# A layer of attention and mixture-of-experts on eight cores: a gather ring of 20 buffers, a weight chunk loaded earlier, and row-sum inverses on ScalarE

## The chip, the cores and the metric

The kernel runs on all 8 cores of one Trainium2 chip (trn2); the cores exchange nothing. The metric is the device time of one execution on the slowest core, in microseconds. Engines are named as the profile names them: PE (TensorE), DVE (VectorE), ACT (ScalarE), POOL (GpSimd) and SP (SyncE, which here issues DMAs).

## What is computed

One transformer layer on x of 4 x 4096 x 1024, 16 heads of 64, then a mixture of 8 experts of which each row uses 2:

```
L_q = exterior(x_bigram @ W1_q, x_bigram @ W2_q)      # 6 numbers per head, normalised
JL_k = exterior(x @ W1_k, x @ W2_k) @ J6.T
attn = softmax(causal(L_q . JL_k * 6 ** -0.5)); v = x @ W_v + b_v
x = layernorm(x + (attn @ v) @ W_o + b_o)
scores = softmax(x @ w_router); w, e = top_2(scores); w /= sum(w)
y = sum over the 2 experts of w * ((silu(x @ w_gate[e]) * (x @ w_up[e])) @ w_down[e])
x = layernorm(x + y)
```

## The kernel before

Each core takes half of the query rows of one batch element, 16 tiles of 128 rows, against all 32 key tiles, and then sends those 2048 rows through the experts. The program has two blocks; nothing of the second starts before every engine has finished the first.

**Attention** (`phase_ab`). Queries go in four groups g of 4 tiles (512 rows). For each group there are 8 pairs P of heads (`P = 8 * g + p`, so 32 pairs), and for each pair a loop over key tiles of 5, 13, 21 or 29 steps (`SG_STEPS`), 544 steps in all. One step n is: PE computes scores of two heads into `pS` (L530); ACT takes the exponential of 128x1024 into one of five `PT` buffers (L662); DVE multiplies by the causal mask in the last 5 steps of a pair (L700); PE accumulates `pAV` (L549, probabilities times V) and `pSum` (L554, probabilities times ones, the row sums). PE runs the scores three steps ahead of `attend` (`LAG = 3`), and the first `attend` of a pair comes one step later still, so that the step behind a pair's end has none. `pAV` and `pSum` exist once, so the first `attend` of the next pair waits (`av_free`) until DVE has copied them out.

That copying is `read_out(P, step)` on DVE. Step 0 copies `pAV` to `avs` (L707) and `pSum` to `ss` (L708). Steps 1 to 4 take the reciprocal of a quarter of `ss` each (L712). Step 5 multiplies the two into `attnT` (L719), which the output projection reads. Steps 0 to 5 come 0, 3, 3, 4, 4, 4 iterations after the pair's end for P under 8, and 0, 3, 4, 5, 6, 7 after it for the others.

All engines run the same list of iterations `it`, and each does its own part of an iteration in a fixed order. Between the steps stand side tasks from the table `TASKS`, which a planner (`_plan`) fills ahead of time: projections of the next group's K, Q and V, the output projection `wo` of the last group, the normalisation and routing of its rows (`rs`, `nm`, `th`, `tl`, `rt`, `ch`, `rk`) and the scatter of finished rows to the expert-sorted array `xdisp` (`sd`, POOL). They share two PSUM banks `side`, which DVE empties in turn. After the last pair (P = 31) the last group's projection and routing run alone.

POOL loads the first chunk of gate and up weights (`WB0`, 8 DMAs of 512 KB) behind the last V projection, at L492.

**Experts** (`phase_d`). The 2048 rows, two visits each, are sorted by expert into `NI = 39` items of 128 slots. DVE first clears the four gather buffers `xg` (L1258), then works out the plan from the counts (L1261 to L1298): `idx`, the row each slot fetches. A slot without a row gets an index beyond the array, so that the gather leaves its buffer as it was. POOL gathers item by item into `xg[i % 4]` (L1042). For item i from 4 on it waits until PE has transposed item i - 4 (`row_t`) and DVE has taken its last columns (`metad`). Behind item 7 POOL issues the load of the second weight chunk, `load_gu(1)`, 8 DMAs of 512 KB into `WB[1]` (L1022).

Weights come in 11 chunks c of the hidden width; for each chunk PE goes over 10 quads j of 4 items (the last has 3). An item is 8 matmuls of 128x256 (L1122). In chunk 0 the rows must first be turned: `turn_rows(i)` makes 8 transposes into `pX[i % 2]` (L1132), and DVE (even i, L1305) or ACT (odd i, L1206) copies them to `XT`. PE turns the four items of quad j + 1 in one piece, then multiplies quad j:

```
if j < NQUAD - 1:
    for it in range(quad_items(j + 1)):
        turn_rows(4 * j + 4 + it)
te.wait_ge(xt_v, ...); te.wait_ge(xt_s, ...)
```

After each quad ACT applies silu (L1202), DVE multiplies (L1237), PE transposes the product (L1140), DVE copies it (L1247), and SP spills it to HBM for the first seven chunks. After chunk 10 come the down projection (four column parts, 156 items) and the last normalisation.

## Time and profile before

| | us |
|---|---|
| median of 3 runs (lowest, highest) | 1860.3 (1852.53, 1862.01) |
| the profiled execution | 1854.89 |
| its span on core 5, the slowest (cores 1820.9 to 1853.3) | 1853.3 |
| PE busy in the span | 1453.6 (78%) |
| DVE busy | 766.2 (41%) |
| ACT busy | 714.1 (39%) |
| POOL busy | 422.4 (23%) |
| DMA moved | 167.19 MB, mean 90 GB/s |

The span is what lies between the first and the last instruction of a core; the execution is 1.6 us longer. Busy shares are means over stages with different limits, so the table says only that no engine is full throughout. PEclk and "granted clock" are TensorE's clock as a share of full speed (1.00 is 2.4 GHz, 0.50 is 1.2 GHz). The trace read here is that of core 5 unless a row names another.

### The profile page before, as it was taken

The page shows a single profiled execution, that of the slowest core. Times are in us where ns is not written, and L with a number is a line of the kernel's source. Part 1 is how long each engine was busy: PE and PEld are TensorE (multiplying, and loading weights), DVE is VectorE, ACT ScalarE, POOL GpSimd, SP SyncE. Part 2 cuts the span into 40 slices and gives each one's busy share as a digit, 9 for nine tenths or more (in the row PEclk, how much of TensorE's full clock was granted, in tenths as well). Part 3 has the DMA queues.
Part 4 walks back from the last instruction along what each step waited for, and adds up shares of the span by engine and source line. Part 5 has one row for each costly group of instructions (what it writes and reads, how often), then busy time and mean ns, then how long its engine had stood idle before and what let it go on. Part 6 is the DMA issues. An engine that isn't in the chain of part 4 may idle for free. (4 is left out here: it accounts for less than half of the span.)

```text
span 1853.3 us, 34842 instructions; the slowest of 8 cores (1820.9 to 1853.3 us)
## 1 busy us (share of the span) xinstructions
PE 1453.6 (78%) x11602; PEld 846.7 (46%) x11602; DVE 766.2 (41%) x1826; ACT 714.1 (39%) x928; POOL 422.4 (23%) x488
## 2 busy tenths in 40 slices
PE   1786787699779999899961267999999998788870
PEld 1332232233223333233221256888789996566550
DVE  0567668765664535632264323222223320000164
ACT  0032443467447687699910122111111112222224
POOL 1110012201210002200012333100001005778650
PEclk9998788999889999999975578999999999999995
DMA  9522012311111051100001553888866779776567
GB/s 184 79 40 31 12 30 58 75 18 30 52 52 24 1 92 47 58 13 1 1 25 57 103 139 80 150 145 144 153 129 116 129 131 229 165 140 119 128 178 249
DMA packets 93576, 167.19 MB, mean 90 GB/s; under 512 B 13606, under 2 KB 58542, under 8 KB 93280
## 3 DMA queue, kind: packets, MB, share of 16 engines
q0 software_dynamic: 43072, 112.24, 33.1%
q1 hardware_dynamic: 50336, 52.73, 9.7%
q8 instruction: 103, 1.69, 0.4%
q14 instruction: 65, 0.53, 0.1%
HBM read 215.29 MB, written 40.21 MB: 138 GB/s over the span
## 5 line engine op out<-in xcount | busy, mean ns | idle before, releaser
L662 ACT ACTIVATE PT<-pS 128x1024 bf16<-128x1024 f32 x544 | 523.3, 1053 | 280.1 <-PE pS L530 277.5
L1122 PE MATMUL pGU<-W,XT 128*128 x4524 | 553.4, 277 | 55.5 <-issue 53.6
L1122 PEld LDWEIGHTS pGU<-W,XT 128*128 128x128 bf16 x4524 | 433.9, 99 | 151.4 <-issue 96.2
L549 PE MATMUL pAV<-PT,Vs 128*64 128x512 bf16 (+3 forms) x1280 | 233.0, 385 | 66.0 <-DVE ss L708 47.9
L530 PE MATMUL pS<-QZ,KT 64*128 64x512 bf16 (+3 forms) x1280 | 219.2, 361 | 22.5 <-ACT PT L662 17.0
L554 PE MATMUL pSum<-PT,ones 128*64 128x512 bf16 (+3 forms) x1280 | 222.6, 367 | 0.0
L1202 ACT ACTIVATE sG<-pGU 128x512 bf16<-128x512 f32 x110 | 64.5, 586 | 357.6 <-PE pGU L1122 353.5
L1065 POOL DMA_INDIRECT ybuf<-ys,dest x156 | 156.2, 1001 | 80.0 <-ACT ys L1217 45.3
L590 PE MATMUL side<-wv_sb,xT 128*128 128x512 bf16 x512 | 141.0, 415 | 29.1 <-DVE kk L844 21.5
L530 PEld LDWEIGHTS pS<-QZ,KT 64*128 64x128 bf16 x1280 | 60.6, 94 | 219.6 <-issue 213.6
L1237 DVE TENSOR_TENSOR hN<-sG,pGU 128x512 bf16<-128x512 bf16 x110 | 74.2, 675 | 207.1 <-ACT sG L1202 199.4
L549 PEld LDWEIGHTS pAV<-PT,Vs 128*64 128x64 bf16 x1280 | 66.3, 110 | 192.6 <-issue 190.6
L1217 ACT ACTIVATE ys<-pGU,wslot 128x256 bf16<-128x256 f32 x156 | 69.6, 473 | 201.0 <-PE pGU L1122 164.0
L712 DVE RECIPROCAL ss<-ss 128x128 f32<-128x128 f32 x128 | 122.0, 953 | 10.8 <-issue 0.8
L482 POOL TENSOR_TENSOR xlo<-xy,xsc 128x1024 bf16<-128x1024 f32 x16 | 34.3, 2143 | 385.2 <-DVE xsc L784 385.2
L700 DVE TENSOR_TENSOR PT<-PT,masks_sb 128x512 bf16<-128x512 bf16 (+1 forms) x160 | 64.2, 401 | 135.3 <-ACT PT L662 120.8
L1022 POOL DMA_DIRECT2D W<-w_gu x80 | 42.5, 571 | 279.7 <-PE pGU L1122 278.8
L1329 DVE TENSOR_TENSOR cl<-cl,ch 128x768 bf16<-128x768 bf16 x16 | 8.9, 558 | 226.6 <-DMA ch<-ybuf 223.0
L590 PEld LDWEIGHTS side<-wv_sb,xT 128*128 128x128 bf16 x512 | 46.2, 104 | 110.5 <-issue 77.9
L607 PE MATMUL side<-wo_sb,attnT 128*128 128x512 bf16 x256 | 73.2, 421 | 17.2 <-DVE attnT L719 6.5
L554 PEld LDWEIGHTS pSum<-PT,ones 128*64 128x64 bf16 x1280 | 73.2, 115 | 7.9 <-issue 2.2
L851 DVE TENSOR_TENSOR Vs<-side,bvb 128x512 bf16<-128x512 f32 x64 | 44.3, 692 | 77.6 <-PE side L590 73.5
(178 smaller groups left out, 1235.7 us busy)
## 6 DMA issues: line engine op xcount, KB each, us to landing
W<-w_gu POOLq DMA_DIRECT2D x88, 512.0 KB, 17.7
W<-w_dn POOLq DMA_DIRECT2D x32, 512.0 KB
xT<-x_t POOLq DMA_DIRECT2D x32, 256.0 KB, 3.9
xy<-xq SPq DMA_DIRECT2D x16, 512.0 KB, 4.2
out_q<-og SPq DMA_DIRECT2D x16, 512.0 KB, 3.2
hsp<-hT SPq DMA_DIRECT2D x63, 128.0 KB
XT<-hsp SPq DMA_DIRECT2D x9, 896.0 KB, 30.7
xP<-xp_t POOLq DMA_DIRECT2D x16, 256.0 KB, 3.8
```

Source lines behind the costliest of these rows:

```text
L530: ins = te.matmul(pS[n % 2][:, 512 * i + po:512 * i + po + w], KT[r, kc * 128:(kc + 1) * 128], q[r, qo:qo + w], start=True, stop=True)
L549: ins = te.matmul(pAV[64 * i:64 * i + 64, qo:qo + w], V[:, kc, p + 8 * i, :], PT[n % NP][:, 512 * i + po:512 * i + po + w], start=(s == 0) ...
L554: ins = te.matmul(pSum[64 * i:64 * i + 64, qo:qo + w], ones[:], PT[n % NP][:, 512 * i + po:512 * i + po + w], start=(s == 0), stop=lastone ...
L590: ins = te.matmul(side_ps[b][:], xT[t % NX][:, dc, :], wv_sb[:, dc, nh * 512:(nh + 1) * 512], start=(dc == 0), stop=(dc == 7))
L607: ins = te.matmul(side_ps[b][:], attnT[(8 * (qt // 4) + p) % 10][:, c:c + 128], wo_sb[:, p, nh * 512:(nh + 1) * 512], start=(p == 0), stop ...
L662: s.activation(PT[n % NP][:], pS[n % 2][:], AF.Exp, bias=0.0, scale=SCALE).then_inc(expd, 1)
L712: v.reciprocal(ss[:, c], ss[:, c])
L1065: g.indirect_dma_start(ybuf_h[q], bass.IndirectOffsetOnAxis(ap=dest[:, i:i + 1], axis=0), ys[m % NY][:], None, bounds_check=visits, oob_is ...
L1122: return te.add_instruction(mybir.InstMatmult(name=nc.get_next_instruction_name(), start_tensor_calc=first, stop_tensor_calc=final, tile_s ...
L1202: s.activation(sG[n % 2][:, 0:k, :], pGU[n % 2][:, 0:k, 0:128], AF.Silu).then_inc(silu, 1)
L1217: s.activation(ys[m % NY][:], pGU[(m % 4) // 2][:, 2 * (m % 2), :], AF.Copy, scale=wslot[:, m % NI:m % NI + 1]).then_inc(y_sb, 1)
L1237: v.tensor_tensor(hN[n % 2][:, 0:k, :], sG[n % 2][:, 0:k, :], pGU[n % 2][:, 0:k, 128:256], ALU.mult)
```

## The change

**Row sums.** For the pairs P under `PLOG = 24` (the first three groups) DVE no longer copies `pSum` nor takes reciprocals. ACT reads `pSum` with a logarithm, which frees the bank (semaphore `logs`), and one iteration later takes exp(-log) of `ss` in place (`inverse`). The next pair's first `attend` on PE waits for `av_free`, now given after the copy of `pAV`, and for `logs`. DVE's product for `attnT` moves to two iterations after step 0 and waits for `inverse`. Pairs 24 to 31 stay as they were.

**Weights.** `WB1` is the region of `WB[1]`, which holds V of the first 16 key tiles during attention. POOL now loads the second chunk into it inside attention, when pair 31 has done its step 15.

**Gathers.** `NXG = 20` buffers take the place of 4, so the first 20 gathers wait only for the plan. `load_gu(1)` is gone from behind item 7. On PE the turning of item 4j + 4 + it stands behind the matmuls of item 4j + it, and each item waits for its own copy. The buffers are no longer cleared: a slot without a row now fetches row 0 of its expert (`xrow` is multiplied by 0), and only items past the last expert still have an index out of bounds.

```
+                if it == PRE + pair_first(31) + 17 + LAG:
+                    gq.wait_ge(av, freed(pair_first(31) + 15))
+                    for e in range(NE):
+                        gq.dma_start(out=WB1[:, e, :], in_=wgu_h[1][:, e, :]).then_inc(w_in[1], 16)
...
                 if s == 0 and P:
                     te.wait_ge(av_free, P)
+                    te.wait_ge(logs, min(P, PLOG))
...
+            ends = {PRE + pair_first(P) + SG_STEPS[P // 8] - 1: P for P in range(PLOG)}
             s.wait_ge(setup, 1)
             for it in range(LAST_ITER):
                 n = it - PRE
+                P = ends.get(it - LAG - 1)
+                if P is not None:
+                    if P:
+                        s.wait_ge(attn_done, P)
+                    s.wait_ge(av, pair_first(P) + SG_STEPS[P // 8])
+                    s.activation(ss[:], pSum[:], AF.Ln).then_inc(logs, 1)
+                P = ends.get(it - LAG - 2)
+                if P is not None:
+                    s.drain()
+                    s.activation(ss[:], ss[:], AF.Exp, bias=0.0, scale=-1.0).then_inc(inverse, 1)
...
-                    v.tensor_copy(avs[:], pAV[:])
-                    v.tensor_copy(ss[:], pSum[:]).then_inc(av_free, 1)
+                    if P < PLOG:
+                        v.tensor_copy(avs[:], pAV[:]).then_inc(av_free, 1)
+                    else:
+                        v.tensor_copy(avs[:], pAV[:])
+                        v.tensor_copy(ss[:], pSum[:]).then_inc(av_free, 1)
+                elif step < 5 and P < PLOG:
+                    return
...
+                    if P < PLOG:
+                        v.wait_ge(inverse, P + 1)
                     v.tensor_tensor(attnT[P % 10][:], avs[:], ss[:], ALU.mult).then_inc(attn_done, 1)
...
-                    for after in ((0, 3, 3, 4, 4, 4)[step], (0, 3, 4, 5, 6, 7)[step]):
+                    for after in ((0, 0, 0, 0, 0, 2)[step], (0, 3, 4, 5, 6, 7)[step]):
...
-            g.wait_ge(zeroed, 1)
             for i in range(NI):
-                if i >= 4:
-                    g.wait_ge(row_t, i - 3)
-                    g.wait_ge(metad, i - 3)
+                if i >= NXG:
+                    g.wait_ge(row_t, i - NXG + 1)
+                    g.wait_ge(metad, i - NXG + 1)
...
-                if i == 7:
-                    load_gu(1)
...
-                    if c == 0:
-                        if j < NQUAD - 1:
-                            for it in range(quad_items(j + 1)):
-                                turn_rows(4 * j + 4 + it)
-                        te.wait_ge(xt_v, (4 * j + quad_items(j) + 1) // 2)
-                        te.wait_ge(xt_s, (4 * j + quad_items(j)) // 2)
                     if n >= 2:
                         te.wait_ge(hid, n - 1)
                     for it in range(quad_items(j)):
+                        if c == 0:
+                            if it % 2 == 0:
+                                te.wait_ge(xt_v, 2 * j + it // 2 + 1)
+                            else:
+                                te.wait_ge(xt_s, 2 * j + it // 2 + 1)
...
+                        if c == 0 and 4 * j + 4 + it < NI:
+                            turn_rows(4 * j + 4 + it)
...
-            for k in range(4):
-                v.memset(xg[k][:], 0.0)
-            v.drain().then_inc(zeroed, 1)
...
-            v.scalar_tensor_tensor(idx[:], inv[:], 65536.0, xrow[:], ALU.mult, ALU.add)
+            v.tensor_tensor(xrow[:], rk[:], xrow[:], ALU.mult)
+            v.drain()
+            v.scalar_tensor_tensor(idx[:], ei[:], 2048.0, xrow[:], ALU.mult, ALU.add)
```

DVE between the copies of pair 0 and those of pair 1, before (`avs` and `ss` are the copied sums, `PT` the probabilities, `side` the side tasks' banks; the line numbers are those of each kernel):

```order
L700 TENSOR_TENSOR PT4_64<-PT4_64,masks_sb_100 128x4x128
L726 TENSOR_SCALAR QZ0_84<-QT_83,rowm_sb_101 128x512
L851 TENSOR_TENSOR Vs_56<-side0,bvb_80 128x512
L712 RECIPROCAL ss_82<-ss_82 128x128 x2
L700 TENSOR_TENSOR PT0_60<-PT0_60,masks_sb_100 128x2x128
L851 TENSOR_TENSOR Vs_56<-side1,bvb_80 128x512
L712 RECIPROCAL ss_82<-ss_82 128x128 x2
L719 TENSOR_TENSOR attnT0_66<-avs_81,ss_82 128x512
L700 TENSOR_TENSOR PT1_61<-PT1_61,masks_sb_100 128x2x128
L844 COPY kk0_87<-side0 128x128
L707 COPY avs_81<-pAV 128x512
L708 COPY ss_82<-pSum 128x512
```

The same place in the changed kernel:

```order
L746 TENSOR_TENSOR attnT0_67<-avs_82,ss_83 128x512
L720 TENSOR_TENSOR PT4_65<-PT4_65,masks_sb_101 128x4x128
L753 TENSOR_SCALAR QZ0_85<-QT_84,rowm_sb_102 128x512
L878 TENSOR_TENSOR Vs_57<-side0,bvb_81 128x512
L720 TENSOR_TENSOR PT0_61<-PT0_61,masks_sb_101 128x2x128
L878 TENSOR_TENSOR Vs_57<-side1,bvb_81 128x512
L720 TENSOR_TENSOR PT1_62<-PT1_62,masks_sb_101 128x2x128
L871 COPY kk0_88<-side0 128x128
L728 COPY avs_82<-pAV 128x512
```

The four reciprocals and the copy of `pSum` are gone, and the product for pair 0 stands ahead of the mask of pair 1's last step (`PT4`) instead of behind the mask of pair 2's first (`PT0`).

ACT at the end of pair 0 in the changed kernel; before, the same place holds only the `PT` rows (`sc` is the scores' semaphore, `av` that of `attend`):

```order
L682 ACTIVATE PT1_62<-pS0 128x1024 [waits sc,av]
L682 ACTIVATE PT2_63<-pS1 128x1024 [waits sc,av]
L673 ACTIVATE ss_83<-pSum 128x512 [waits av]
L682 ACTIVATE PT3_64<-pS0 128x1024 [waits sc,av]
L677 ACTIVATE ss_83<-ss_83 128x512
L682 ACTIVATE PT4_65<-pS1 128x1024 [waits sc,av]
L682 ACTIVATE PT0_61<-pS0 128x1024 [waits sc,av]
```

The logarithm stands between two exponentials and waits for the last `attend` of the pair; the inverse stands behind the next exponential.

PE at the first quad of chunk 0, before (`xg` are gather buffers, `tab` holds weight addresses, `pGU` takes the products):

```order
L1132 MATMUL pX1<-ident_43,xg3_13107 128x128 x8
L1160 TENSOR_LOAD tab_13087
L1122 MATMUL pGU0<-W0_48,XT_13082 128x256 x8
L1160 TENSOR_LOAD tab_13087
L1122 MATMUL pGU0<-W0_48,XT_13082 128x256 x8
L1160 TENSOR_LOAD tab_13087
L1122 MATMUL pGU0<-W0_48,XT_13082 128x256 x8
L1160 TENSOR_LOAD tab_13087
L1122 MATMUL pGU0<-W0_48,XT_13082 128x256 x8
L1132 MATMUL pX0<-ident_43,xg0_13104 128x128 x8
```

The same place in the changed kernel:

```order
L1156 MATMUL pX1<-ident_43,xg3_13074 128x128 x8
L1183 TENSOR_LOAD tab_13054
L1146 MATMUL pGU0<-W0_48,XT_13050 128x256 x8
L1156 MATMUL pX0<-ident_43,xg4_13075 128x128 x8
L1183 TENSOR_LOAD tab_13054
L1146 MATMUL pGU0<-W0_48,XT_13050 128x256 x8
L1156 MATMUL pX1<-ident_43,xg5_13076 128x128 x8
L1183 TENSOR_LOAD tab_13054
L1146 MATMUL pGU0<-W0_48,XT_13050 128x256 x8
```

The transposes of items 4 to 7 no longer stand in one piece ahead of a quad; each stands behind the 8 matmuls of one item, and each item has a gather buffer of its own. On POOL the 8 loads into W1 move from behind the eighth gather to behind the scatters of the third group, ahead of the last group's tasks; the rest of that queue keeps its order.

## Rows read from the trace of the kernel before

**Rows 1.** Windows by stage: busy us (instructions) PE, PEld, DVE, ACT, POOL; clock; DMA.

```profile
117.00:222.00 105.00, 73.02 (x534) 31.81 (x534) 79.35 (x148) 36.23 (x42) 4.75 (x9) 0.81 0.17 25
222.00:429.00 207.00, 171.11 (x1236) 65.26 (x1236) 139.58 (x342) 105.30 (x121) 32.57 (x28) 0.90 0.20 42
429.00:682.00 253.00, 223.46 (x1614) 78.65 (x1612) 136.94 (x342) 166.56 (x187) 34.70 (x31) 0.93 0.22 46
...
279.00:321.00 42.00, 32.56 (x208) 12.20 (x206) 33.89 (x91) 15.95 (x21) 10.89 (x8) 0.84 0.23 59
```

**Rows 2.** Costliest groups of the page: busy us, mean ns, idle before.

```profile
L712 DVE RECIPROCAL ss<-ss 128x128 f32<-128x128 f32 x128 | 122.0, 953 | 10.8 <-issue 0.8
L1202 ACT ACTIVATE sG<-pGU 128x512 bf16<-128x512 f32 x110 | 64.5, 586 | 357.6 <-PE pGU L1122 353.5
```

**Rows 3.** Waits, whole trace, then 117 to 222: us, times, longest.

```profile
PE pAV L549 <- DVE ss L708: 47.9, 25, 6.2
...
PE pAV L549 <- DVE ss L708: 26.4, 7, 6.2
```

**Rows 4.** Timeline at a pair's end, first group: start, duration, [idle before].

```profile
144.78 0.69 DVE L719 TENSOR_TENSOR attnT<-avs,ss 128x512 bf16<-128x512 f32 x1
...
146.69 0.68 DVE L708 COPY ss<-pSum 128x512 f32<-128x512 f32 x1
147.52 0.64 PE L549 MATMUL pAV<-PT,Vs 128*64 128x512 bf16 x2 [4.98 <-DVE ss L708]
```

**Rows 5.** Timeline of POOL at the start of the gathers.

```profile
1032.59 1.05 POOL L1042 DMA_INDIRECT xg<-xdisp,idx  x1 [24.03 <-DVEq L1298]
...
1036.48 1.01 POOL L1042 DMA_INDIRECT xg<-xdisp,idx  x1 [0.27 <-issue]
...
1044.21 4.37 POOL L1022 DMA_DIRECT2D W<-w_gu  x8
```

**Rows 6.** Timeline of PE in the first weight chunk.

```profile
1036.33 1.01 PE L1132 MATMUL pX<-ident,xg 128*128 128x128 bf16 x8 [16.42 <-DMA xg<-xdisp,idx]
...
1041.37 1.86 PE L1132 MATMUL pX<-ident,xg 128*128 128x128 bf16 x16 [0.85 <-ACT XT L1206]
...
1074.89 4.14 PE L1132 MATMUL pX<-ident,xg 128*128 128x128 bf16 x32 [20.27 <-DMA xg<-xdisp,idx]
...
1086.60 1.64 PE L1132 MATMUL pX<-ident,xg 128*128 128x128 bf16 x16 [2.39 <-DVEq L1306]
...
1092.86 1.06 PE L1132 MATMUL pX<-ident,xg 128*128 128x128 bf16 x16
1096.78 1.59 PE L1132 MATMUL pX<-ident,xg 128*128 128x128 bf16 x16 [2.86 <-DVEq L1306]
...
1153.62 2.78 PE L1122 MATMUL pGU<-W,XT 128*128 x24
```

**Rows 7.** The chain that ended last: two quads of a later chunk.

```profile
1397.19 3.49 PE pGU L1122 x32
1400.91 3.49 PE pGU L1122 x32
```

**Rows 8.** The first window of rows 1, on core 0.

```profile
117.00:222.00 105.00, 69.04 (x540) 30.89 (x538) 80.50 (x150) 37.55 (x43) 4.78 (x10) 0.87 0.17 26
```

**Rows 9.** Timeline of ACT: the exponentials of one pair.

```profile
663.90 19.36 ACT L662 ACTIVATE PT<-pS 128x1024 bf16<-128x1024 f32 x21 [0.56 <-PE pS L530]
```

**Rows 10.** Timeline of ACT: table loads up to 1000 us.

```profile
63.33 1.28 ACT L669 ACT_TABLE_LOAD   x1 [63.33 <-DVE nrm L762]
```

**Rows 11.** Window late in attention.

```profile
920.00:930.00 10.00, 10.00 (x70) 2.92 (x70) 0.40 (x2) 10.00 (x12) 0.00 (x0) 1.00 0.00 0
```

**Rows 12.** Line L492, the first chunk's eight loads.

```profile
DMA to landing us min/median/max: 6.7/17.5/25.7
```

**Rows 13.** Timeline of DVE: first memset, first step of the plan.

```profile
1019.99 0.92 DVE L1258 MEMSET xg<- 128x1032 bf16 x1 [14.46 <-PEq L442]
...
1024.34 0.17 DVE L1261 COPY n_t<-pH 128x8 f32<-128x8 f32 x1 [0.19 <-issue]
```

More of the change, by code:

```diff
@@ L70 @@
 NS = 3
+PLOG = 24
 def pair_first(P):
@@ L303, in build_program @@
         WB0 = at("W0", [128, NE, 2048], BF16, A_W0)
+        WB1 = at("W1", [128, NE, 2048], BF16, A_W1)
         with ExitStack() as st1:
             phase_ab(nc, st1, sem, at, xt_h, xpt_h, xq_h, masks_h, fold_h, rowm_h, ident_h, wkq_h, wv_h, bvb_h, wo_h,
[L306 removed]
+                     bob_h, wr_h, wgu_h, ctab_h, tri_h, xdisp_h, xfd_h, ident, epsb, ctab, trib, maccb, WB0, WB1, w_in)
         with ExitStack() as stD:
             phase_d(nc, stD, sem, at, wgu_h, wd_h, out_h, xdisp_h, xfd_h, hsp_h, ybuf_h,
[L309 removed]
+                    WB0, WB1, w_in, ident, ctab, trib, maccb, epsb)
     return nc
 def phase_ab(nc, st, sem, at, xt_h, xpt_h, xq_h, masks_h, fold_h, rowm_h, ident_h, wkq_h, wv_h, bvb_h, wo_h,
[L314 removed]
+             bob_h, wr_h, wgu_h, ctab_h, tri_h, xdisp_h, xfd_h, ident, epsb, ctab, trib, maccb, WB0, WB1, w_in):
     ps = lambda *a: st.enter_context(nc.psum_tensor(*a))
@@ L409, in phase_ab @@
     side_free = sem("sidef")
+    logs = sem("logs")
+    inverse = sem("inverse")
     norm_in = sem("ss")
@@ L916, in _ @@
                 for step in range(6):
-                    for after in ((0, 3, 3, 4, 4, 4)[step], (0, 3, 4, 5, 6, 7)[step]):
+                    for after in ((0, 0, 0, 0, 0, 2)[step], (0, 3, 4, 5, 6, 7)[step]):
                         P = ends.get(it - 4 - after)
-                        if P is not None and after == ((0, 3, 3, 4, 4, 4) if P < 8 else (0, 3, 4, 5, 6, 7))[step]:
+                        if P is not None and after == ((0, 0, 0, 0, 0, 2) if P < PLOG else (0, 3, 4, 5, 6, 7))[step]:
                             read_out(P, step)
@@ L924, in phase_d @@
 def phase_d(nc, st, sem, at, wgu_h, wd_h, out_h, xdisp_h, xfd_h, hsp_h, ybuf_h,
-            WB0, w_in, ident, ctab, trib, maccb, epsb):
+            WB0, WB1, w_in, ident, ctab, trib, maccb, epsb):
     ps = lambda *a: st.enter_context(nc.psum_tensor(*a))
     XT = at("XT", [128, NQUAD, 8, 512], BF16, A_XT)
-    WB = [WB0, at("W1", [128, NE, 2048], BF16, A_W1)]
+    WB = [WB0, WB1]
     WE = at("WEA", [128, NE, 768], BF16, A_EA)
@@ L939, in phase_d @@
     ys = [at("ys%d" % i, [128, 256], BF16, A_SG + 512 * i) for i in range(NY)]
-    xg = [at("xg%d" % i, [128, XROW], BF16, A_EA + 2080 * i) for i in range(4)]
     o = A_HR
+    NXG = 20
+    xg = [at("xg%d" % i, [128, XROW], BF16, A_EA + 2080 * i if i < 5 else o + 7744 + 2080 * (i - 5)) for i in range(NXG)]
     n_t = at("n_t", [128, NE], F32, o)
@@ L982, in phase_d @@
     planned = sem("planned")
-    zeroed = sem("zeroed")
     wd_in = [sem("wdA"), sem("wdB")]
-    row_in = [sem("row%d" % i) for i in range(4)]
+    row_in = [sem("row%d" % i) for i in range(NXG)]
     row_out = sem("row_out")
@@ L1036, in _ @@
             g.wait_ge(planned, 1)
-            g.wait_ge(zeroed, 1)
             for i in range(NI):
-                if i >= 4:
-                    g.wait_ge(row_t, i - 3)
-                    g.wait_ge(metad, i - 3)
-                g.indirect_dma_start(xg[i % 4][:].bitcast(I32), None, xdisp_h,
+                if i >= NXG:
+                    g.wait_ge(row_t, i - NXG + 1)
+                    g.wait_ge(metad, i - NXG + 1)
+                g.indirect_dma_start(xg[i % NXG][:].bitcast(I32), None, xdisp_h,
                                      bass.IndirectOffsetOnAxis(ap=idx[:, i:i + 1], axis=0),
-                                     bounds_check=rows, oob_is_err=False).then_inc(row_in[i % 4], 16)
-                if i == 7:
-                    load_gu(1)
+                                     bounds_check=rows, oob_is_err=False).then_inc(row_in[i % NXG], 16)
             g.wait_ge(row_t, NI)
@@ L1127, in turn_rows @@
             def turn_rows(i):
-                te.wait_ge(row_in[i % 4], 16 * (i // 4 + 1))
+                te.wait_ge(row_in[i % NXG], 16 * (i // NXG + 1))
                 if i >= 2:
@@ L1163, in _ @@
                                         dc == 0, dc == 7)
-                    ins.then_inc(gu, 1)
+                        if it == quad_items(j) - 1:
+                            ins.then_inc(gu, 1)
+                        if c == 0 and 4 * j + 4 + it < NI:
+                            turn_rows(4 * j + 4 + it)
                     if n:
@@ L1252, in take_meta @@
             def take_meta(i):
-                v.wait_ge(row_in[i % 4], 16 * (i // 4 + 1))
-                v.tensor_copy(metas[:, i, :], xg[i % 4][:, 1024:1032].bitcast(F32))
+                v.wait_ge(row_in[i % NXG], 16 * (i // NXG + 1))
+                v.tensor_copy(metas[:, i, :], xg[i % NXG][:, 1024:1032].bitcast(F32))
                 v.drain().then_inc(metad, 1)
-            for k in range(4):
-                v.memset(xg[k][:], 0.0)
-            v.drain().then_inc(zeroed, 1)
             v.wait_ge(count, 1)
@@ L1289, in _ @@
             v.tensor_tensor(inv[:], rk[:], ni[:], ALU.is_ge)
-            v.scalar_tensor_tensor(xrow[:], ei[:], 2048.0, rk[:], ALU.mult, ALU.add)
+            v.tensor_tensor(xrow[:], rk[:], ni[:], ALU.is_lt)
             v.tensor_single_scalar(e7[:], ei[:], 7.0, ALU.min)
             v.drain()
-            v.scalar_tensor_tensor(idx[:], inv[:], 65536.0, xrow[:], ALU.mult, ALU.add)
+            v.tensor_tensor(xrow[:], rk[:], xrow[:], ALU.mult)
+            v.drain()
+            v.scalar_tensor_tensor(idx[:], ei[:], 2048.0, xrow[:], ALU.mult, ALU.add)
             v.tensor_tensor(adr[:], e7[:].unsqueeze(2).to_broadcast([128, NI, 12]),
```

5 lines of the change are left out of this document (1 added, 4 removed).

## The prediction

> **What bounds the kernel now.** I read the windows by stage first. In [rows 1] the reader should see attention's first group of queries (117 to 222 us): DVE is busy 79.4 of 105 us in 148 instructions, and PE 73.0, at a granted clock of 0.81. Neither is full, but DVE has nearly no slack: most of its instructions stand behind a drain, and [rows 2] shows what one costs, 0.08 us of idle time ahead of each reciprocal (10.8 us over 128). In the second group (222 to 429) PE is busy 171 of 207 us, in the third (429 to 682) 223 of 253. Within the second, 279 to 321 is a stretch of 42 us in which DVE runs 91 instructions for 33.9 us, which is full with such gaps, and PE drops to a clock of 0.84.
>
> The chain says little of attention, since it changes engines every microsecond; the waits say it at once. PE stood 47.9 us in 25 waits for DVE's copy of the row sums [rows 3], 26.4 of it in seven pairs of the first group. The timeline shows how one arises: DVE finishes the product of the last pair (144.78), masks, copies `pAV` and then `pSum` (146.69), all without a pause, and PE has waited 4.98 us when the copy ends [rows 4]. The copy is late because reciprocals and side tasks stood ahead of it, not because it waits.
>
> Then the timelines of POOL and PE after attention. The first gather is issued at 1032.59, the loads of the second weight chunk at 1044.21, and the next rows reach PE at 1074.89, after an idle time of 20.27 us [rows 5, 6]: the gathers stand in the DMA queues behind 4 MB of weights. From there chunk 0 needs 10.2 us per quad (1086.60 to 1096.78, the start of one batch of transposes to the next), with a stall of 2.86 us in each for a copy. A quad of a later chunk starts 3.72 us behind the last and computes 3.49 [rows 7]. Chunk 0 ends at 1156.4.
>
> **The change part by part: attention.** DVE loses, per pair under 24, four reciprocals of 0.953 us [rows 2], the copy of 0.68 us [rows 4] and four gaps of 0.08: 3.81 + 0.68 + 0.34 = 4.8 us. The product stays. What that is worth depends on who is next.
> - First group: 7 such pairs lie in the window, 34 us of DVE. The window cannot shrink by all of it, since PE is busy 73.0 us there. Core 0 does the same work in 69.0 us at a clock of 0.87 [rows 8], and with fewer stalls core 5 should too. I add 9 us of idle time that stays (PE waiting for scores and masks), 78 us, and get **27 us**. Ends: 0 (PE's side work is late instead) and 34.
> - Second group: PE is idle 36 us in all. I count the relief in full only where DVE is full: the pair of 279 to 321 [rows 1] and, taken like it, the two behind it, 3 x 4.8 = **14 us**. Ends 3 and 30.
> - Third group: its side work is the same and comes in two pairs, which I take likewise, **10 us**. Ends 2 and 20.
> - ACT gains two activations of 128x512 per pair. No row shows a logarithm or an exponential of that size; the nearest is silu of 128x512 from PSUM, 0.586 us [rows 2]. Below it lies nothing I would trust; above it, the 0.92 us that one exponential of 128x1024 takes in a run (19.36 us for 21, [rows 9]). I take 0.6, so 1.2 us per pair. In the first group ACT is busy 36 of 105 us, so it is covered. If that cover were gone it would cost 8 x 1.2 = 10 us. It is gone where neither PE nor DVE has side work: from 663.9 ACT runs 19.36 us without a gap [rows 9], and the pair takes 20. Three pairs are like that (two at the end of the second group, one at the end of the third): 3.6 us lost, less some 0.3 us each that PE waits there for the copy of `pSum` now. **3 us lost.**
> - New waits. ACT's logarithm waits for the last `attend`. Behind it in ACT's queue stands the exponential that PE's scores two steps on wait for. That `attend` follows the scores directly on PE, and at 0.64 us for a pair of its matmuls at half clock [rows 4] it takes about as long as the exponential that ACT has in hand, so I cost the wait at nothing; DVE's product waits for `inverse` with masks and side copies queued behind it, about half a microsecond now and then, and is inside the 9 us above. Next late after the change is PE itself.
>
> Attention: 27 + 14 + 10 - 3 = **48 us**, ends 15 and 75.
>
> Between ACT's uses of logarithm and exponential no table is loaded: the only load up to 1000 us is the one ahead of the first logarithm [rows 10], with 544 exponentials and 28 logarithms behind it, so I take nothing for it.
> The Trainium skill (ScalarE: Activation LUTs, "Table sets: the hidden batching unit") has the rule that speaks against the change: calls should be batched by table set, and alternating between sets costs a load and a drain at each switch, some 2.7 us; by that rule, if the two functions were in different sets, ScalarE would get 48 more switches, an estimate of 130 us from that page, and the change would lose on ScalarE more than it wins on VectorE. The same section names one set that holds both, and with that the trace agrees.
>
> **The weights.** The 8 loads move to about 923 us, when the DMA share is 0.00 and POOL is idle [rows 11]. The eight loads of the first chunk land within 26 us [rows 12], so these are through by 952. POOL issues eight in 4.4 us [rows 5]; behind them in its queue stands its work on the last group, which needs that group's projection first. So they cost nothing there; SP's reload of `xy` for the last rows falls at their end and could be a few us late, and it has slack. What they free is the queue after 1044.
>
> **Chunk 0.** The four memsets and their gaps, 1019.99 to 1024.34 [rows 13], stand ahead of the plan, and PE's count is ready by then: 4.35 us gone, 0.25 added for one more step and drain, **4 us**. Then, on the clock of before: POOL issues a gather each 1.30 us (1032.59 to 1036.48 for three) and the first reaches PE 3.7 us later [rows 5, 6]. All 39 are issued by 1083 and landed by 1087. PE has turned items 0 to 3 at 1042.3 (behind 1041.37, two items of 0.93 each). From there an item costs 3.49 / 4 = 0.87 us of matmuls, 1.06 / 2 = 0.53 of transposes, and 0.1 that I add for its wait, 1.5 us: 33 x 1.5 = 49.5. Two items at half clock first, each 1.01 us of transposes (1036.33) and some 1.4 of matmuls, 2 x 2.4 = 4.8; the last four without transposes, 3.9; the product's transposes, 0.23 a quad, 2.1. Sum 60.3, end at 1102.6 against 1156.4: 53.8 us. PE turns the last item near 1096, 9 us behind its landing, so the gathers don't bound it. I take off 6 us for stalls that stay: DVE has two copies of rows, four of `metas`, one product and one copy of the product in each 6 us quad, some 4.7 us with gaps. **48 us**; ends 30 and 54. The few hundred slots that now fetch a row instead of nothing add DMA bytes that the 1.30 us cadence leaves room for.
>
> Sum: 48 + 4 + 48 = 100 us. The profiled execution took 1854.9 us, so **1755 us**; it lies 5.4 us (0.3%) under the median of the three runs, inside their spread.
>
> **The rivals.**
> - *PE was the bound in attention.* For it: in the second and third group PE is busy 83 and 88%. Against it: clock 0.81 to 0.93 shows stalls between, and they end on DVE. Attention then gives 20 instead of 48: 1783 us.
> - *Chunk 0 keeps its pace.* For it: each quad ends on a copy by DVE [rows 6], which the change does not shorten, only spreads. Then only the idle 20.3 us, the 4 us of memsets and 6 of the start go: 30 + 48, 1777 us.
> - *ACT and DVE lock into each other (slower).* For it: `logs` joins a third engine to each pair's end, ACT's queue is in order, and DVE's product now waits for ACT with masks behind it that ACT's next PT buffers need in turn. Against it: ACT is idle two thirds of the first group. At the worst wait seen now (6.2 us, [rows 3]) in all 24 pairs, 149 - 48 = 101 us lost and no relief, less 52 of chunk 0: 1903 us. It decides from 2.6 us lost per pair net, (52 + 9) / 24.
> - *Tables are switched.* 48 loads of 1.28 us [rows 10] on ACT; hidden in the first group, and 8 x (2.6 + 1.2) = 30 us lost in the third alone: 1785 us.
> - *The relief cascades*: the clock goes to full in all three groups, and attention gives 75: 1728 us.
> - *The two gains are eaten elsewhere*, say because chunks 1 and 2 now wait for weights or spills: within 0.5%.
>
> **How the numbers follow.** Forecast 0.60; PE-bound 0.15; pace kept 0.12; cascade 0.07; lock 0.03; eaten 0.02; tables 0.01. The range runs from the cascade (1725) to both smaller-gain rivals at once with some left (100 - 28 - 22 = 50 less a part, 1800). A measurement of this kernel can tell about 0.5% (9 us) from no change. Faster 0.95, same 0.02, slower 0.03.
>
> **What would show it.** Right: the window of the first group near 78 us long with a clock above 0.85; PE's wait for DVE at a pair's first `attend` under 10 us in all; DVE's busy time down by 24 x 4.5 = 108 us and ACT's up by 29; the ACT rows of the logarithm near 0.6 us; no table load; no idle time of PE over 3 us inside chunk 0, its quads 6 to 6.5 us apart, 60 to 66 us from item 0 to its end; W1 landed before 960. Wrong: exponentials that wait for `pSum` by a microsecond or more, gathers whose rows land later than their turn, a chunk 2 that waits for its weights.

## The result and the profile after

The change took 1779.6 us (median of 4 runs, 1761.4 to 1845.0) beside 1858.9 for the kernel before on the same chip: a ratio of 0.9549, 95% interval 0.9509 to 0.9590, about 84 us less. (The run of 1845.0 was disturbed, with cores 0 to 3 at a clock of 0.89, and the ratio leaves it out, so that it compares a median of 1773.9 with 1858.9; of the experiments below, the ones shown without a ratio had too few undisturbed runs for one.) The forecast was 1755, with a range of 1725 to 1800. The profiled execution took 1785.4 us, 30 more than forecast.

The first view to open is the one of the cores. Before, all eight ended alike: the median of cores 0 to 3 and that of cores 4 to 7 were both about 1841 us. After:

```profile
core 3: 1783.6 us, clock 0.925
core 5: 1728.1 us, clock 0.937
die 0 (median of its cores): 1770.6 us, clock 0.930
die 1 (median of its cores): 1730.7 us, clock 0.938
```

Cores 4 to 7 took 111 us less, cores 0 to 3 only 71, and the metric is the slowest core. In all four runs of the change the slowest core is one of 0 to 3.

Attention first, on core 3, by windows cut where each group of queries now ends (the 8th, 16th and 24th copy of `pAV`, 190.5, 376.1 and 621.8 us; in the trace of before 220.6, 428.7 and 681.0 on the same core). Compare with [rows 1]:

```profile
core 3: us, PE busy (x) PEld busy (x) DVE busy (x) ACT busy (x) POOL busy (x), PEclk, DMA share, GB/s
117.00:190.00 73.00, 63.13 (x533) 28.95 (x534) 48.49 (x113) 41.70 (x53) 4.95 (x10) 0.93 0.27 37
190.00:376.00 186.00, 161.23 (x1246) 62.89 (x1240) 104.17 (x302) 115.45 (x140) 33.37 (x28) 0.96 0.22 47
376.00:622.00 246.00, 221.15 (x1616) 78.21 (x1614) 103.54 (x302) 174.78 (x203) 34.84 (x31) 0.94 0.22 47
```

The groups gained 30.1, 22.5 and 6.6 us. PE's same matmuls of the first group take 63 us in place of 73, since the granted clock there is 0.93 in place of 0.81. The new rows on ACT, DVE's copy and product, and PE's wait, from the groups by line and from the waits (117 to 930 and 117 to 880 us of core 3):

```profile
L746 DVE TENSOR_TENSOR attnT<-avs,ss 128x512 bf16<-128x512 f32 x32 | 25.5, 796 | 16.8 <-ACT ss L677 13.4 <-issue 2.8
L728 DVE COPY avs<-pAV 128x512 f32<-128x512 f32 x24 | 16.6, 691 | 16.5 <-PE pSum L563 14.3 <-issue 2.2
L677 ACT ACTIVATE ss<-ss 128x512 f32<-128x512 f32 x24 | 15.1, 630 | 1.9
L673 ACT ACTIVATE ss<-pSum 128x512 f32<-128x512 f32 x23 | 14.1, 614 | 2.8 <-PE pSum L563 2.8
...
PE pAV L558 <- DVE avs L728: 11.6, 7, 2.8
```

The direction of the wait has turned: DVE's copy now waits for PE (14.3 us in 11 waits), where PE had waited 47.9 us for DVE [rows 3]. The logarithm and the exponential cost 0.61 and 0.63 us, and no table load stands among them.

The page confirms the books: DVE is busy 108 us less than before and ACT 26 more.

```profile
PE 1428.1 (80%) x11602; PEld 833.8 (47%) x11602; DVE 658.1 (37%) x1703; ACT 739.9 (41%) x976; POOL 423.0 (24%) x488
```

Then chunk 0. The two dies part here. PE's timeline on core 5, the rows before which it waited ([rows 6] shows before):

```profile
984.09 1.87 PE L1146 MATMUL pGU<-W,XT 128*128 x8
...
995.53 0.61 PE L1156 MATMUL pX<-ident,xg 128*128 128x128 bf16 x8 [0.43 <-DVEq L1331]
...
1002.22 0.61 PE L1156 MATMUL pX<-ident,xg 128*128 128x128 bf16 x8 [0.68 <-DVEq L1331]
...
1009.11 0.61 PE L1156 MATMUL pX<-ident,xg 128*128 128x128 bf16 x8 [0.75 <-DVEq L1331]
...
1015.92 0.61 PE L1156 MATMUL pX<-ident,xg 128*128 128x128 bf16 x8 [0.82 <-DVEq L1331]
```

A quad takes 6.8 us (10.2 before), 5.3 of it four items of 1.32 us, and each has one stall of 0.7 to 0.8 us for a copy. From item 0 the chunk lasts 64 us. And on core 3:

```profile
982.79 1.87 PE L1146 MATMUL pGU<-W,XT 128*128 x8
...
990.83 0.37 PE L1146 MATMUL pGU<-W,XT 128*128 x1 [1.17 <-issue]
991.56 0.39 PE L1146 MATMUL pGU<-W,XT 128*128 x1 [0.36 <-issue]
992.29 0.37 PE L1146 MATMUL pGU<-W,XT 128*128 x1 [0.33 <-issue]
994.47 0.59 PE L1146 MATMUL pGU<-W,XT 128*128 x2 [1.81 <-issue]
996.68 0.37 PE L1146 MATMUL pGU<-W,XT 128*128 x1 [1.62 <-issue]
997.43 0.40 PE L1146 MATMUL pGU<-W,XT 128*128 x1 [0.38 <-issue]
1008.56 1.01 PE L1156 MATMUL pX<-ident,xg 128*128 128x128 bf16 x8 [10.73 <-DVEq L1331]
```

In its third item PE gives out single matmuls with gaps in which it waits for nothing that the profile shows ("issue"), then nothing for 10.7 us, for a copy by DVE. DVE and ACT are as silent, and their rows name no engine of the core as the cause:

```profile
1007.70 0.69 DVE L1330 COPY XT<-pX 128x1024 bf16<-128x1024 bf16 x1 [25.23 <-remote]
...
1007.85 1.02 ACT L1232 ACTIVATE XT<-pX 128x1024 bf16<-128x1024 bf16 x1 [19.56 <-remote]
```

PE's row of the transposes that DVE copies at 1007.70 starts at 984.45 in the same timeline and ends at 985.5. But DVE waits for the semaphore `row_t`, and the trace records the update that DVE needs at 1007.61, 22 us later; DVE starts 0.09 us behind it. For ACT's copy at 1007.85 the update stands at 1007.76, 19 us behind the end of PE's row. On core 5 each of the 39 updates of `row_t` comes within 0.02 us of that end, and a waiting engine starts 0.09 us behind it there too. So DVE and ACT were not slow to react: PE's signal came late. ("remote" says just that: the semaphore was updated, and no instruction of the core had ended then.) The ends of PE's rows are modelled, so the trace doesn't tell whether the transposes themselves finished late or only their signal did.

Meanwhile POOL went on, a gather each 1.27 us, until the ring was full with the twenty-fourth. The row of POOL that follows, and from the DMA view the dynamic queue, 985 to 1007 us, of core 3 and then of core 5:

```profile
1008.41 1.01 POOL L1068 DMA_INDIRECT xg<-xdisp,idx  x1 [4.94 <-remote]
```

```profile
q0 software_dynamic: 1296, 4.25, 81.3%
```

```profile
q0 software_dynamic: 1324, 4.37, 79.6%
```

The gathers move at the same rate on both (packets, MB and share of the 16 engines), and on core 5 nothing stalls. On cores 0 to 3 the engines are back for good about when the last gather that was queued is through. On cores 0 and 2 DVE gets one copy in before that, on core 1 ACT does, and on core 2 ACT is back 4 us before. From the DMA records and the timelines, in us:

```
                                core 0    core 1    core 2    core 3
queued gathers all through      1003.7    1004.4    1012.6    1007.2
DVE copies again               994.6 and  1006.7   993.0 and  1007.7
                                1004.8              1012.9
ACT copies again                1004.6   992.7 and  1008.5    1007.9
                                          1006.8
```

From the first gather to the last copy of a transposed row, cores 0 to 3 take 94 to 98 us and cores 4 to 7 take 68 to 70; before it was 111 to 116 on all.

### The profile page after: what moved, and what is told of

It reads as the page before. It is cut to its first block and busy times, and to the rows that moved or that the text cites. A ratio compares the mean times of both kernels' runs of the same rounds, so it can differ in the third digit from the quotient of the medians.

```text
span 1783.6 us, 34784 instructions; the slowest of 8 cores (1709.1 to 1783.6 us)
## 1 busy us (share of the span) xinstructions
PE 1428.1 (80%) x11602; PEld 833.8 (47%) x11602; DVE 658.1 (37%) x1703; ACT 739.9 (41%) x976; POOL 423.0 (24%) x488
## 5 line engine op out<-in xcount | busy, mean ns | idle before, releaser
L1146 PEld LDWEIGHTS pGU<-W,XT 128*128 128x128 bf16 x4524 | 429.0, 98 | 162.1 <-issue 111.2
L558 PE MATMUL pAV<-PT,Vs 128*64 128x512 bf16 (+3 forms) x1280 | 227.4, 376 | 30.8 <-DVE PT L720 11.9
L563 PE MATMUL pSum<-PT,ones 128*64 128x512 bf16 (+3 forms) x1280 | 216.2, 357 | 0.0
L599 PE MATMUL side<-wv_sb,xT 128*128 128x512 bf16 x512 | 134.4, 399 | 32.2 <-DVE kk L871 20.8
L1049 POOL DMA_DIRECT2D W<-w_gu x72 | 38.2, 575 | 288.5 <-PE pGU L1146 288.1
L1273 DVE COPY hT<-pH 128x512 bf16<-128x512 bf16 x70 | 29.2, 418 | 119.0 <-DMA hsp<-hT 110.5
```

The lines of the kernel that those rows point to most:

```text
L558: ins = te.matmul(pAV[64 * i:64 * i + 64, qo:qo + w], V[:, kc, p + 8 * i, :], PT[n % NP][:, 512 * i + po:512 * i + po + w], start=(s == 0) ...
L563: ins = te.matmul(pSum[64 * i:64 * i + 64, qo:qo + w], ones[:], PT[n % NP][:, 512 * i + po:512 * i + po + w], start=(s == 0), stop=lastone ...
L599: ins = te.matmul(side_ps[b][:], xT[t % NX][:, dc, :], wv_sb[:, dc, nh * 512:(nh + 1) * 512], start=(dc == 0), stop=(dc == 7))
L1146: return te.add_instruction(mybir.InstMatmult(name=nc.get_next_instruction_name(), start_tensor_calc=first, stop_tensor_calc=final, tile_s ...
```

## The experiments

**Theories.** A: on cores 0 to 3 PE, DVE and ACT stand until a backlog of queued gathers is gone, and they do so because the transfers that bring them their program wait behind it. (The DMA view lists queues q8 and q14 of kind "instruction". On core 3 no packet of them starts between 983.8 and 1009.9 us, on core 5 four do.) The first half of A is what the runs test; the second is weighed at the end. B: the slots without a token, which now all fetch one row, make it a hot one. C: cores 0 to 3 are slower there anyway. D (from the fifth run on): the ring must be deep. "The stretch" is always from the first gather to the start of the last copy of a transposed row into `XT`.

**1. The logarithm alone** (kernel before, with the change's parts on `PLOG`, `logs`, `inverse`, and nothing of chunk 0).

> The kernel before with the row-sum change alone (logarithm and exponential on ACT for the first 24 pairs); weights and gathers as before. In the changed kernel attention ended 60 us earlier than before on the profiled core (682 to 622 us at the end of the third group), so if the parts add up: 60 us faster, ratio 0.968 (0.965 to 0.971), the expert stage unchanged. If attention's gain had been partly due to other parts or is given back in the expert stage: less than 50 us.

1791.5 us, ratio 0.9647 [0.9603, 0.9692], with both dies alike (medians 1786 and 1781) and a stretch of 111 to 117 us on all cores.

**2. Chunk 0 alone** (the changed kernel without those parts).

> The changed kernel with PLOG = 0 and the row sums on DVE as before: early second chunk, ring of 20, interleaved transposes. Stage times of the changed kernel say 46 us on the cores of die 1 (first gather to end of chunk 0, 128 before, 74 to 76 now, less what the later chunks vary) but only 20 to 25 us on die 0, where DVE, ACT and PE stand for 25 us. If the slowest core counts with that stall: 20 to 30 us faster, ratio 0.984 to 0.989. If the stall depends on what attention did (its position in time): 45 to 50 us, 0.974.

1831.9 us, ratio 0.9900 [0.9843, 0.9956]. The stretch is 94 to 99 us on cores 0 to 3 and 69 to 70 on cores 4 to 7, as in the whole change, with DVE's wait of 25.9 us on core 3. The queued gathers are through at 1065.1 us there, and DVE comes back at 1067.4. So the stall does not need ScalarE's part, and the gains add up within their intervals (some 0.004 to 0.006 each): 0.035 + 0.010 = 0.045, and the whole change has 0.045.

**3. Eight buffers.**

```diff
-    NXG = 20
+    NXG = 8
```

> The changed kernel with 8 gather buffers instead of 20. Theory A (backlog): the instruction transfers that should come near 990 us land on die 0 only at 1009, when the 24 gathers issued ahead have landed; code waits behind queued gathers. With at most 8 gathers ahead the stall shrinks from 25 us to under 9 and the slowest core gains 15 to 20 us: ratio to before 0.945. Theory B (idle slots read one row of each expert, a hot address) and theory C (die 0 is slower whatever the depth) expect the stall to stay: 0.955.

1771.3 us, ratio 0.9456 [0.9399, 0.9513]. The stretch falls to 82 to 92 us on cores 0 to 3, and stays 69 on the others: for A. POOL has to stop sooner, the queue runs dry sooner (985.7 us on core 3), and the engines stand for less (DVE 7.3 us there, until 985.4).

**4. No hot row.** A slot without a token fetches row p of its expert in place of row 0.

```diff
+            v.scalar_tensor_tensor(xrow[:], inv[:], ctab[:, C_P:C_P + 1], xrow[:], ALU.mult, ALU.add)
+            v.drain()
```

> The changed kernel with idle slots fetching row p of their expert (p the partition) instead of all row 0; one DVE step and drain more, 0.3 us. Theory B (hot address): the 25 us stall on die 0 goes, ratio 0.942. Theories A and C: no change within 0.5%, ratio 0.955.

Median 1779.7 us; the stretch is 94 to 97 and 68 to 70 us, unchanged. B falls.

**5. Four buffers** (`NXG = 4`), as many as before the change.

> The changed kernel with 4 buffers for gathered rows in place of 20, everything else as changed. Theory A (on cores 0 to 3 code transfers wait behind queued gathers): at most 4 gathers are outstanding, 1.1 MB, so the stretch from the first gather to the last copy of a transposed row falls from 95 to 98 us to 75 or less on cores 0 to 3 and stays 69 to 72 on cores 4 to 7; against the kernel before a ratio of 0.94 to 0.95. Theory D (the ring must be deep, the depth is what the change gained): rows come late on all cores, the stretch grows to 85 or more on cores 4 to 7 too, ratio 0.96 or more.

1757.3 us, ratio 0.9502 [0.9470, 0.9535]. The stretch is 80 to 84 us on cores 0 to 3, not quite the 75 that I expected, and 70 to 71 on the others. The dies draw together:

```profile
die 0 (median of its cores): 1744.9 us, clock 0.939
die 1 (median of its cores): 1727.0 us, clock 0.942
```

D falls: of the ring's depth nothing is left.

The 10 us that cores 0 to 3 still need more are not one stall but a slower pace. PE on core 3, two rows before which it waited for DVE, a quad apart:

```profile
1002.67 0.61 PE L1156 MATMUL pX<-ident,xg 128*128 128x128 bf16 x8 [1.03 <-DVEq L1331]
...
1011.41 0.61 PE L1156 MATMUL pX<-ident,xg 128*128 128x128 bf16 x8 [1.49 <-DVEq L1331]
```

A quad takes 8.7 us where core 5 of the change needs 6.8. In nearly every quad one update of `row_t` comes 1 to 2 us behind PE's row, on each of cores 0 to 3; on cores 4 to 7 all that are recorded come within 0.02 us. It looks like the long stall in small.

**6. The weights late, ring of 20 kept.**

```diff
+                if i == 7:
+                    load_gu(1)
```

and the early loads are left out.

> The changed kernel with the loads of the second weight chunk back behind the eighth gather, ring of 20 kept. If the early load is what matters (A: anything of 4 MB ahead of the rows and of the code stalls all engines), the idle time of 20 us in chunk 0 comes back on all eight cores, first gather to last copy 95 to 110 us on both dies, ratio 0.965 to 0.975. If the deep ring alone carries the gain, the stretch stays as in the changed kernel (95 to 98 and 68 to 70) and the ratio 0.955.

The stretch did what was expected, 93 to 99 us on all cores, and PE waits for rows behind the weights as before (waits of cores 3 and 5, 965 to 1090 us):

```profile
PE pX L1154 <- DMA xg<-xdisp,idx: 37.3, 4, 24.0
...
PE pX L1154 <- DMA xg<-xdisp,idx: 36.6, 4, 23.4
```

The time did not: 1772.3 us, ratio 0.9576 [0.9548, 0.9605], all but that of the change. On cores 0 to 3 the stretch was 94 to 98 us with the weights early too. There the early load took away one wait of some 24 us and the backlog of gathers put another of 25 in its place; only cores 4 to 7, which don't set the metric, were freed. My number failed because I had added the stall to cores that had one already.

**7. ScalarE's part for 8 pairs** (`PLOG = 8`).

> The changed kernel with the inverse on ScalarE for the first 8 pairs only. By the sizes read from the changed trace (30 us in the first group, 22 in the second, 7 in the third) attention ends 27 to 31 us later: ratio 0.970. By the sizes of my forecast (24 of 48 after ScalarE's cost) 21 us later: ratio 0.966. If the relief of the first group alone sets PE's clock for the later groups, less than 15 us: ratio under 0.963.

1797.5 us, ratio 0.9723 [0.9694, 0.9753]. The last exponential of attention comes 25 us later than with 24 pairs (mean of the eight cores, 897.1 and 872.0); the eighth copy stands at 187.0 us on core 3. So the first group is worth 33 us by itself, and the other two some 25, between the two sizes expected. (The two ratios differ by 0.017, 32 us, but their intervals leave room for 25.)

**8. ScalarE's part for all 32 pairs** (`PLOG = 32`).

> The changed kernel with the inverse on ScalarE for all 32 pairs. In the last group ScalarE is busy 217 of 250 us and PE 232, VectorE 103: the 8 x 1.2 us of ScalarE are on the path for the most part and VectorE's relief is worth nothing: 0 to 8 us slower than the changed kernel, ratio 0.955 to 0.960. The rival, that VectorE's share still holds PE there, would give 5 us or more, ratio under 0.953.

The profiled execution took 1758.3 us, 0.950 of the 1850.3 us of the kernel before on that chip; the median of all four runs is 1785.4. The last exponential comes at 860.8 to 872.5 us in place of 869.0 to 876.8, and the first gather 91 to 98 us behind it in place of 99 to 104. The first of these is no gain of the last group: its 24th copy comes earlier as well, and from there to the last exponential it takes 251 us in both (means of the eight cores). I had expected a small loss. There was none, and what is gained lies behind attention, where the last pair's product is ready sooner; how much of it reaches the end stays open.

**9. The old order of chunk 0, with 4 buffers.** PE does the transposes of a quad ahead of the matmuls of the one before, and waits for all four copies:

```diff
+                        if j < NQUAD - 1:
+                            for it in range(quad_items(j + 1)):
+                                turn_rows(4 * j + 4 + it)
+                        te.wait_ge(xt_v, (4 * j + quad_items(j) + 1) // 2)
+                        te.wait_ge(xt_s, (4 * j + quad_items(j)) // 2)
...
-                        if c == 0 and 4 * j + 4 + it < NI:
-                            turn_rows(4 * j + 4 + it)
```

> The changed kernel with 4 buffers and with PE's order of chunk 0 as before: the transposes of a quad all ahead of the matmuls of the quad before it, which wait for all four copies. If that order made the pace of 10.2 us per quad before, chunk 0 ends some 20 to 30 us later than with 4 buffers and the new order (0.950 of the kernel before): ratio 0.961 to 0.966. The rival: the old pace came from rows and weights in the queues, which are gone here, and the new order is worth under 5 us: ratio under 0.953.

1785.1 us, ratio 0.9622 [0.9548, 0.9697], a stretch of 93 to 97 us on all cores. On core 5:

```profile
1006.65 1.05 PE L1156 MATMUL pX<-ident,xg 128*128 128x128 bf16 x16 [2.52 <-DVEq L1330]
1007.90 5.19 PE L1146 MATMUL pGU<-W,XT 128*128 x32 [0.20 <-issue]
1012.92 0.39 PE L1164 MATMUL pH<-ident,hN 128*128 128x128 bf16 x4
1013.14 1.06 PE L1156 MATMUL pX<-ident,xg 128*128 128x128 bf16 x16
1016.78 1.05 PE L1156 MATMUL pX<-ident,xg 128*128 128x128 bf16 x16 [2.58 <-DVEq L1330]
```

That is 10.1 us a quad, with no weights in the queue and the rows there in time: the order made the pace of [rows 6]. The new one, 6.8, is worth 3.3 us a quad on cores 4 to 7. On cores 0 to 3, which set the metric, a quad of run 5 takes 8.7 us, and the new order is worth 1.4: the stretch shrinks by some 14 us there and by 23 on the others.

**10. VectorE's load given back.** Four reciprocals of the same size per pair into a scratch tile that nobody reads; the inverse is still ScalarE's. They come 3, 3, 4 and 4 iterations after the pair's end, the old places of the first group; the pairs 8 to 23 had them 3 to 6 after it before.

```diff
                 elif step < 5 and P < PLOG:
-                    return
+                    c = slice(128 * (step - 1), 128 * step)
+                    v.drain()
+                    v.reciprocal(scr[:], avs[:, c])
```

> The changed kernel with four reciprocals of 128x128 per pair under 24 given back to VectorE at their old places; they write a scratch tile that nobody reads, and nobody waits for them. If VectorE's total load is what bound attention, most of the 60 us goes away: with the copy of the row sums still gone (24 x 0.76 us) and the product early, attention ends 10 to 25 us ahead of before, ratio 0.973 to 0.980. The rival: the wait came from the chain at a pair's end (copy of the sums, product late), and load off that chain is free: attention stays 50 us or more ahead, ratio 0.955 to 0.960.

1826.8 us, ratio 0.9801 [0.9731, 0.9871]. The windows of its core 1, to be read beside [rows 1]:

```profile
117.00:222.00 105.00, 75.68 (x587) 33.69 (x585) 77.24 (x145) 47.48 (x60) 5.27 (x10) 0.87 0.18 26
222.00:429.00 207.00, 169.21 (x1253) 63.35 (x1252) 137.90 (x338) 117.59 (x141) 33.32 (x28) 0.92 0.20 42
429.00:682.00 253.00, 224.51 (x1620) 78.04 (x1618) 132.28 (x334) 176.77 (x206) 34.82 (x31) 0.94 0.22 46
```

DVE is nearly as full as before. The last exponential comes at 916 to 927 us: some 9 us of the 58 are left. In the first group, where the places are the old ones, the eighth copy comes 1 to 7 us earlier than before and not 30. So it was VectorE's time, and not the chain at a pair's end, that bound the first group; for the next two the run says the same with the load packed closer.

**11. Gathers issued slowly** (19 buffers, a memset and a drain on GpSimd behind each).

```diff
+                if i < NI - 1:
+                    g.memset(slack[:], 0.0)
+                    g.drain()
```

> The changed kernel with 19 buffers and, on GpSimd, a memset of a scratch tile and a drain behind each gather, so that a gather is issued every 1.8 to 2.2 us in place of 1.3 with no limit by buffers to speak of. Theory A in the form that the rate of the queued bytes delays the code on cores 0 to 3: the queue never fills, the stall goes, first gather to last copy 80 to 85 us on all cores, ratio 0.948 to 0.953. Its rival, that the number of outstanding gathers or the ring's place in memory does it: the stretch stays 95 us or more on cores 0 to 3.

Median 1904.7 us, and it told little. The drain waits for the gather's own work, and a gather comes each 4.1 us in place of the 2 that I meant, so rows were the bound:

```profile
1015.28 1.01 POOL L1069 DMA_INDIRECT xg<-xdisp,idx  x1 [2.65 <-issue]
1016.29 0.55 POOL L1073 MEMSET slack<- 128x520 f32 x1
1019.36 1.01 POOL L1069 DMA_INDIRECT xg<-xdisp,idx  x1 [2.52 <-issue]
```

One thing it shows: with the queue never full, the stretch is the same on both dies (164 to 165 and 163 to 167 us), and on all eight cores every update of `row_t` comes within 0.02 us. C falls with it, and so does a share of the ring's place in memory.

**12. Six buffers** (`NXG = 6`).

> The changed kernel with 6 buffers: between 4 buffers (0.950, 80 to 84 us from first gather to last copy on cores 0 to 3) and 8 (0.946, 82 to 92 us). Theory A: 80 to 86 us, ratio 0.946 to 0.951. If the depth beyond 4 costs nothing until 20, the stretch on cores 4 to 7 is 69 us and the ratio again the same.

1764.3 us, ratio 0.9474 [0.9390, 0.9558]. The stretch against the number of gathers that may be under way:

```
buffers          4         6         8         20
cores 0 to 3   80 - 84   81 - 86   82 - 92   94 - 98 us
cores 4 to 7   70 - 71   69 - 70   69        68 - 70 us
latest row_t   1.8 - 2.0 1.8 - 4.1 4.5 - 7.6 19 - 23 us   (cores 0 to 3)
ratio          0.9502    0.9474    0.9456    0.9549
```

("Latest row_t" is the longest time between the end of PE's row and the update that a waiting engine got; on cores 4 to 7 it is 0.02 us at most.) The three small rings can't be told from each other by the ratio. Against 20, the intervals of 4 and 8 buffers overlap only at the edge (0.9535 and 0.9513 against 0.9509), that of 6 by more (0.9558), and they come from different chips; the stretch is what tells them apart. A version with 4 buffers and all 32 pairs on ScalarE, which these runs point to, wasn't tried.

## Why the prediction was right, and where it wasn't

The range held, by two misses of opposite sign: attention gave more than forecast, chunk 0 less. There is luck in it, as the time lies nearer to those of two rivals whose mechanism fell (1777 and 1783) than to the forecast. With the slowest cores, those of 0 to 3:

```
term                          forecast    measured
first group                     27          30     (33 with 8 pairs alone)
second group                    14          22.5
third group                     10           6.6
ScalarE on the path             -3         (in the three above)
attention                       48          51 to 62, mean 58 (last exponential)
memsets                          4          3 on cores 0 to 3, 0 on cores 4 to 7
chunk 0                         48          23 on core 3, 50 on core 5
```

**Attention**: the mechanism was right, its sizes were not all. DVE lost 108 us of busy time, the figure forecast; without that loss most of the gain is gone (run 10). The rates of ScalarE were right, 0.61 and 0.63 us for 0.6. The tables stayed in place. The Trainium skill (ScalarE: Activation LUTs, "Table sets: the hidden batching unit") puts both functions into one set as well; by that rule, the trace agrees. The size that failed most is the second group's. There I counted the relief of the three pairs that [rows 1] showed full, 14 us; all eight were worth 22.5. And I left the clock out of the sum of the first group: 9 us of idle time were added to PE's 69, for 78; the window is 73 us, PE busy 63.1 of it at 0.93. The rival that PE bounds attention falls, and so does the lock of ACT and DVE: the product's waits for the inverse sum to 13.4 us in nine, and nobody stood behind them for long. PE's wait at a pair's first `attend` is 11.6 us; I had said under 10. (The lock's price was summed wrongly: it took 48 us of relief off 149 although it had said that none was left. Nothing hung on it.)

**Chunk 0**: the working holds on cores 4 to 7 almost to the digit: 50 us on core 5, item 0 to the end 64 us (60 to 66 forecast), idle times all under 3 us. A quad takes 6.8 us where I said 6 to 6.5, because an item's 1.32 us hold the 5.3 that I had summed, but a copy still comes 0.8 us late once in each. The step that failed is the sentence "so the gathers don't bound it". It looked at cadence and landings alone, which were right, and took it that gathers queued ahead cost nothing. On cores 0 to 3 PE's signals came up to 23 us late while a deep queue of them was under way, and the quads behind the stall took 8.6 us. They lost 27 us by that, and I forecast one time for all cores. The rival "chunk 0 keeps its pace" gave nearly the right total for them (1777 us) by the wrong way: the pace did change, and run 9 shows that the order had made it.

**The weights** landed by 895 us and cost nothing, as said. That they gain 20 us was half right: with 20 buffers, on the cores that count, they gain about nothing (run 6).

The sum for cores 0 to 3, 58 + 3 + 23 = 84 us from 1854.9, is 1771. The profiled execution has 14 more, nearly all of it in the later chunks of core 3 (395 us for the ten of them, 382 on core 5 of before). Core 3 varies by as much from run to run: its span in the runs of 1785.4, 1773.9 and 1761.4 us is 1783.6, 1769.3 and 1753.9.

## What to carry to other kernels

Where a profile shows an engine that waits for a copy, ask whether the copy waits or whether its engine is merely full; giving the load back without the dependency tells the two apart in one run. A deeper ring of prefetched rows need not be free even if the DMA has room: try how few transfers in flight keep the consumer fed; here 4 to 8 did. And read the time of all cores before explaining a total: here two dies ran the same instructions 40 us apart.

## What the runs showed of the hardware

That semaphore updates of PE can come late, with all data in place, while gathers are queued, so that DVE and ACT stand for 20 us and more. On cores 0 to 3 the latest update of `row_t` was 17 to 24 us late on each core with the ring of 20 and the early weights, at about 200 GB/s (4.25 MB in 22 us), in all six such kernels (the change, runs 2, 4, 7, 8 and 10; DVE stood 25.2 to 25.9 us on core 3), and it ended about when the queue ran dry, which the ring's depth sets. In run 5, with 4 buffers, they were 2 us late at most, and with a gather each 4.1 us (run 11) not at all. PE itself gives out single matmuls with "issue" gaps meanwhile; on core 3 it is busy for 5.3 of the 22 us from 985 on, on core 5 for 20.4. Cores 4 to 7 have none of it at the same rate.

Nor does it belong to cores 0 to 3. In the trace of the kernel before it is cores 4 to 7 on which updates of `row_t` come 1 to 2 us late in chunk 0, and cores 0 to 3 on which they come within 0.02 us. In every trace that has late updates, the late die is also the one that lacks records: a third of the landings of DMA are missing there (7363 to 7653 a core in the trace of the change, 11287 to 11306 on the other die). In run 11 such a die has no late update. Whether the recording of the trace has a part in the stall, no run shows, nor what makes one die late and not the other.

Why, stays open, but theory A's reason, program packets that come late, has little left. DVE and ACT start 0.09 us behind the update that they wait for, so it wasn't their program that was missing. The packets start 1.1 to 2.3 us after an engine has come back, not ahead of it: on core 3 DVE copies at 1007.7 and the next packets start at 1009.9 and 1010.1. They start at the same place of the program as on cores 4 to 7, which never stood. And they don't wait for the backlog: on cores 0 and 2 one of 16 KB starts at 996.9 and 994.9, with queued gathers under way for 7 and 18 us more, and takes 0.9 and 2.3 us. So they look like something that the engines ask for as they go on, late because the engines were. The Trainium skill (Runtime: NRT & Kernel Launch, "Instruction fetch mechanics") says the same of the design: an engine fetches its next 16 KiB block while it executes the current one, and the cost is mostly hidden. The 16 KB packets of q8 agree in size; whether they were ahead of need no run here shows.
